# A 26-product scheme over quarters in place of seven products over halves, in the projection of a sandwich block

## The diff under test

The row operand of a pair is cut into 2 x 4 quarters (row tile, quarter of H), the weights into 4 x 4 blocks (quarter of H, 512 columns). The result of a pair is formed from 26 products of one quarter-sized row operand and one quarter-sized weight operand, where the plain way has 32. Each product has 10 steps along H and one bank. A product names its row operand, its weight operand, the earlier product in whose bank it goes on summing (or `None`), and the places of `y` that take the bank's value after it (row tile, column block, sign). So the 26 products form six chains, and the next product of a chain waits until the value before it has been read. VectorE makes 18 row sums for each pair and, in the preparation, 28 weight sums for each of the 10 steps. All 26 weight operands stay in SBUF, and 17 slots hold row quarters and row sums.

```diff
+HQ = HT // 4
+NA4, NVX = 17, 8
...
 PRODUCTS = (
...
+    ("x01", "q12", None, ((0, 2, 1),)),
+    ("s2", "v3", None, ((1, 1, 1), (1, 3, -1))),
+    ("s1", "v10", None, ((0, 3, -1),)),
+    ("s3", "v11", None, ((1, 3, 1),)),
+    ("x13", "q32", None, ((1, 2, 1),)),
+    ("s4", "v9", 1, ((0, 1, -1),)),
+    ("s6", "v12", 3, ((1, 0, 1),)),
+    ("s8", "v6", None, ((0, 0, 1), (0, 3, 1), (1, 0, -1))),
+    ("x02", "v4", 5, ((0, 0, 1), (0, 1, 1))),
+    ("s9", "v5", 6, ((0, 0, -1),)),
+    ("s10", "v25", 4, ((0, 2, -1),)),
+    ("x00", "v28", 8, ((0, 2, 1),)),
+    ("s11", "v1", 9, ()),
+    ("s12", "v20", 0, ((1, 2, -1),)),
+    ("x02", "v16", 12, ((0, 3, -1),)),
+    ("s13", "v22", 13, ((1, 1, -1),)),
+    ("s14", "v13", 2, ((0, 1, 1),)),
+    ("s15", "q01", 15, ((0, 1, 1),)),
+    ("s5", "v27", 10, ((0, 0, -1),)),
+    ("s16", "v2", 16, ((1, 1, -1),)),
+    ("x12", "v7", 7, ((1, 0, 1),)),
+    ("x12", "v18", 19, ()),
+    ("s17", "q00", 18, ((1, 0, 1),)),
+    ("s7", "v23", 20, ((1, 1, 1),)),
+    ("s18", "v14", 21, ((1, 3, 1),)),
+    ("x10", "v26", 23, ((1, 2, 1),)),
 )
+
+ROW_SUMS = (
+    ("s1", "x02", "x03", ALU.add),
+    ("s2", "x13", "s1", ALU.add),
+    ("s3", "x11", "x12", ALU.subtract),
+    ("s4", "x03", "x13", ALU.add),
+    ("s5", "x03", "x00", ALU.subtract),
+    ("s6", "s3", "s5", ALU.subtract),
+    ("s7", "x01", "x11", ALU.add),
+    ("s8", "s7", "x12", ALU.subtract),
+    ("s9", "s8", "x02", ALU.subtract),
+    ("s10", "x13", "s5", ALU.add),
+    ("s11", "x01", "s5", ALU.add),
+    ("s12", "x10", "s7", ALU.subtract),
+    ("s13", "x10", "x11", ALU.subtract),
+    ("s14", "s1", "s13", ALU.add),
+    ("s15", "x00", "s12", ALU.add),
+    ("s16", "x12", "s2", ALU.add),
+    ("s17", "x10", "s10", ALU.subtract),
+    ("s18", "x13", "s13", ALU.subtract),
+)
+
+WEIGHT_SUMS = (
+    (1, "v1", "q10", "q13", "sub"),
+    (2, "v2", "q22", "q21", "sub"),
+    (2, "v3", "q31", "v2", "add"),
+    (2, "v4", "q21", "q31", "sub"),
+    (3, "v5", "q20", "q22", "sub"),
+    (3, "v6", "q10", "v5", "add"),
+    (3, "v7", "q10", "q20", "add"),
+    (3, "v8", "q00", "q30", "add"),
+    (3, "v9", "v8", "v3", "sub"),
+    (4, "v10", "q03", "q33", "neg"),
+    (4, "v11", "q03", "q13", "add"),
+    (4, "v12", "q10", "v11", "sub"),
+    (4, "v13", "q31", "v10", "sub"),
+    (4, "v14", "q31", "q33", "add"),
+    (5, "v15", "v5", "q23", "sub"),
+    (5, "v16", "v15", "v10", "sub"),
+    (5, "v17", "q23", "v2", "sub"),
+    (5, "v18", "v17", "v11", "add"),
+    (6, "v19", "q01", "q11", "add"),
+    (6, "v20", "q12", "v19", "sub"),
+    (6, "v21", "q11", "q12", "sub"),
+    (6, "v22", "v21", "v13", "sub"),
+    (6, "v23", "v19", "v6", "sub"),
+    (7, "v24", "q30", "q32", "sub"),
+    (7, "v25", "q00", "v24", "add"),
+    (7, "v26", "q02", "v20", "add"),
+    (7, "v27", "v12", "v24", "sub"),
+    (7, "v28", "q02", "v25", "sub"),
+)
+
+BLOCKS = ((0, 0), (2, 1), (1, 0), (1, 3), (2, 2), (3, 1), (2, 0), (3, 0), (0, 3), (3, 3), (0, 1), (2, 3), (1, 2), (1, 1), (3, 2), (0, 2))
+OPERANDS = [q for _, q, _, _ in PRODUCTS]
...
+        owed_stores = []
...
+            g, i = divmod(n, 8)
+            for v in owed_stores:
+                store_v(*v)
             slab_ahead(n, 240)
             if n == 0:
+                take_q(0, 0)
                 do("pj_sign", 0)
             do("pj_tern", n)
+            owed_stores = [(g, name) for name in block_names(i) if name in OPERANDS]
             half[0] = True
             yield
             half[0] = False
-            if n % 2:
-                do("pj_sum", n // 2)
+            for at, name, a, b, _ in WEIGHT_SUMS:
+                if at == i:
+                    sum_v(g, name, a, b)
+                    if name in OPERANDS:
+                        owed_stores.append((g, name))
             if n + 1 < 2 * HT:
+                take_q(*divmod(n + 1, 8))
                 do("pj_sign", n + 1)
             yield
-        do("pj_store", HT - 1)
+        for v in owed_stores:
+            store_v(*v)
...
+    def sum_v(g, name, a, b):
+        if any(n not in v_holds or dead(n) for n in v_extra):
+            n = next(n for n in v_extra if n not in v_holds or dead(n))
+            v_extra.remove(n)
+            v_extra.append(n)
+        else:
+            n = next(n for n in range(16) if v_holds[n][0] == g and dead(n))
+        w.v_slot[g, name], w.v_before[g, name] = n, (v_read.get(n), v_stored[n])
+        v_holds[n] = (g, name)
+        do("pj_sum", g, name)
+        for x in (a, b):
+            v_read[w.v_slot[g, x]] = ("pj_sum", g, name)
+        v_read[n] = ("pj_sum", g, name)
+
+    def store_v(g, name):
+        v_stored[w.v_slot[g, name]] += 1
+        do("pj_store", g, name)
...
+    need, first_use = {}, {}
+    for i, (rows_, _, _, _) in enumerate(PRODUCTS):
+        first_use.setdefault(rows_, i)
+    LEAD = 3
+    for name, a, b, _ in reversed(ROW_SUMS):
+        for x in (a, b):
+            if x[0] == "s":
+                first_use[x] = min(first_use.get(x, 99), first_use[name])
+    for name, a, b, _ in ROW_SUMS:
+        for x in (a, b):
+            if x[0] == "x":
+                need[x] = min(need.get(x, 99), first_use[name] - LEAD)
+    for x in first_use:
+        if x[0] == "x":
+            need[x] = min(need.get(x, 99), first_use[x])
+    users_left = collections.Counter()
+    for rows_, _, _, _ in PRODUCTS:
...
+    def take_slot(p, x):
         i, after = slot_free.pop(0)
...
+        w.slot[p, x], w.slot_after[p, x] = i, after
+        mark("slot%d" % i, p, x)
+        rows_used[p, x] = []
+
+    def used(p, x, *u):
+        rows_used[p, x].append(u)
+        if len(rows_used[p, x]) == users_left[x]:
...
+    def a_in(p, x):
+        take_slot(p, x)
+        do("a_in", p, x)
+
+    def a_sum(p, name, a, b):
+        take_slot(p, name)
+        do("a_sum", p, name)
+        used(p, a, "a_sum", p, name)
+        used(p, b, "a_sum", p, name)
+
+    free_banks = []
+    ends = [i for i in range(len(PRODUCTS)) if i not in [q for _, _, q, _ in PRODUCTS]]
+    done_at = [max(i for i, v in enumerate(PRODUCTS) for r, _, _ in v[3] if r == row) for row in range(2)]
+
+    def prod(p, i):
+        x, _, before, reads = PRODUCTS[i]
+        if before is None:
+            n = free_banks.pop(0)
+            w.bank["prod", p, i], w.bank_before["prod", p, i] = n, last.get(n)
+        else:
+            w.bank["prod", p, i] = w.bank["prod", p, before]
+        for r, n, _ in reads:
+            first = not any((r, n) == v[:2] for q in PRODUCTS[:i] for v in q[3])
+            u = ("y_set" if first else "y_add", p, r, n, i)
+            mark(*u)
+            w.y_before[u] = y_last.get((r, n))
+            y_last[r, n] = u
+            if not any((r, n) == v[:2] for q in PRODUCTS[i + 1:] for v in q[3]):
+                mark("y_stat", p, r, n)
+        do("prod", p, i)
+        used(p, x, "prod", p, i)
+        if i in ends:
+            n = w.bank["prod", p, i]
+            last[n] = ("prod", p, i)
+            free_banks.append(n)
+
+    SUMS_AT, LOADS_AT = collections.defaultdict(list), collections.defaultdict(list)
+    for v in ROW_SUMS:
+        SUMS_AT[first_use[v[0]] - LEAD].append(v)
+    for x in sorted(need, key=need.get):
+        LOADS_AT[need[x] - 4].append(x)
+    loads = []
+
+    def rows_at(p, i):
+
+        loads.extend((p, x) for x in LOADS_AT[i])
+        while loads and slot_free:
+            a_in(*loads.pop(0))
+        for name, a, b, _ in SUMS_AT[i]:
+            a_sum(p, name, a, b)
+
+    norms = collections.defaultdict(list)
     def pair(p):
...
+        n = len(PRODUCTS)
+        for i in range(n):
+            rows_at(p, i)
+            if p + 1 < NPR:
+                rows_at(p + 1, i - n)
+            if i in (6, 24):
+                do("res4_in", 2 * p + i // 24)
+            prod(p, i)
+            for v in norms.pop(p * n + i, []):
+                do(*v)
+            for r in range(2):
+                if done_at[r] == i:
+                    final = p + 1 == NPR and r == 1
+                    do("stat4", 2 * p + r)
+                    if final:
+                        do("scale4", 2 * p + r, 2)
+                        do("norm4", 2 * p + r, 2)
+                    else:
+                        norms[p * n + i + 1].append(("scale4", 2 * p + r, 1))
+                        norms[p * n + i + 2].append(("norm4", 2 * p + r, 1))
...
-                    prep_two(0.5 if phase[0] == "abs" else 0.38)
+                    prep_two(0.5 if phase[0] == "abs" else 0.4)
...
+            slot_free += [(i, [("seven", q, NS - 2, 4)]) for i in (*range(9), 13, 14)]
+            slot_free += [(i, [("fc", NF - 1, HT - 1)]) for i in (9, 10, 11, 12, 15, 16)]
+            for i in range(min(LOADS_AT), 0):
+                for x in LOADS_AT[i]:
+                    a_in(0, x)
+            for i in range(23):
+                do("w26_in", i)
...
+    for i in range(23, 26):
+        do("w26_in", i)
+    free_banks += [(ring[0] + i) % 8 for i in range(8)]
```

(149 more changed lines are left out.)

289 lines of the change are left out of this document (110 added, 179 removed).

## The computation

```python
x = x + _layernorm(attn(_layernorm(x), W, b))      # gated scan over time
# ternarize_weight: q * abs_mean, q in {-1, 0, 1} by a threshold of 0.7 * abs_mean
h = jnp.einsum('bsd,hd->bsh', _layernorm(x), ternarize_weight(w_fc))   # D 2048 -> H 5120
h = jnp.square(jax.nn.relu(h))
h = jnp.einsum('bsh,dh->bsd', h, ternarize_weight(w_proj))             # H 5120 -> D 2048
x = x + _layernorm(h)
```

## The kernel as it stood

| | before |
|---|---|
| median of three runs | 3096.24 us |
| the profiled execution | 3107.81 us, span of its slowest core 3106.3 us (cores 3046.7 to 3106.3) |
| TensorE busy | 2997.1 us, 96% of the span, 21060 matmuls |
| VectorE busy | 1643.9 us, 53% |
| ScalarE busy | 1191.2 us, 38% |
| DMA | 562.60 MB, mean 181 GB/s |

### One profiled run, no edit

One profiled execution on the slowest core, in us unless ns is written; L12 is line 12 of the kernel. 1 busy time (PEld: TensorE's weight loads), 2 busy tenths in 40 slices (PEclk: granted clock), 3 DMA queues, 4 the chain that ended last, 5 costly groups with the idle time before them and its releaser, 6 DMA issues.

```text
span 3106.3 us, 55429 instructions; the slowest of 8 cores (3046.7 to 3106.3 us)
## 1 busy us (share of the span) xinstructions
PE 2997.1 (96%) x21060; PEld 2092.9 (67%) x21060; DVE 1643.9 (53%) x2353; ACT 1191.2 (38%) x1871; POOL 324.1 (10%) x518
## 2 busy tenths in 40 slices
PE   6999999988989999999999999999999999999997
PEld 5888888877878854877878778784444444444443
DVE  3355555765766647323667667222544544454454
ACT  4445555544544366554545445331111111111111
POOL 0011111111111111111111111110000000000000
PEclk8889999999999999999999999999999999999999
DMA  8789888888777878565666774219332332333231
GB/s 284 240 229 275 271 251 238 250 210 235 232 222 202 244 259 243 176 170 138 183 190 183 194 200 140 70 56 327 132 116 105 122 118 97 110 126 117 105 116 68
DMA packets 295496, 562.60 MB, mean 181 GB/s; under 512 B 141760, under 2 KB 187968, under 8 KB 281152
## 3 DMA queue, kind: packets, MB, share of 16 engines
q1 hardware_dynamic: 259360, 399.64, 44.9%
q0 software_dynamic: 35872, 159.40, 15.4%
HBM read 372.85 MB, written 154.66 MB: 170 GB/s over the span
## 4 chain that ended last, share of the span: by engine, by line
PE 76%; DMA 9%; DVE 6%; issue 3%; SPq 2%; ACT 2%; POOL 1%; DVEq 0%; ACTq 0%; POOLq 0%
PE psB L1001 15%; PE psA L1001 15%; PE psA L920 13%; PE psA L985 11%; PE psB L985 10%; PE psA L958 7%; DMA xnT<-xn 3%; PE psB L958 3%; DMA slab<-wfc 3%; PE psB L944 2%; SPq L772 1%; DVE st L1064 1%; DVE st L1012 1%; DVE xr L1079 1%; DMA pc<-h_s 1%
## 5 line engine op out<-in xcount | busy, mean ns | idle before, releaser
L920 PE MATMUL psA<-xnT,wt 128*128 128x256 bf16 x8192 | 951.1, 280 | 24.9 <-DMA xnT<-xn 20.9
L920 PEld LDWEIGHTS psA<-xnT,wt 128*128 128x128 bf16 x8192 | 820.6, 100 | 138.6 <-issue 27.0
L1056 DVE TENSOR_TENSOR_SCAN hTr<-gt,hTr 128x256 f32<-128x256 f32 x246 | 181.1, 741 | 355.4 <-ACT hTr L1345 354.5
L1001 PE MATMUL psA<-w,hs 128*128 128x512 fp8e4 x1600 | 351.2, 379 | 1.7 <-DVE hs L1224 1.7
L1001 PE MATMUL psB<-w,hs 128*128 128x512 fp8e4 x1600 | 351.2, 379 | 0.0
L1001 PEld LDWEIGHTS psA<-w,hs 128*128 128x128 bf16 x1600 | 156.5, 98 | 190.7 <-issue 2.2
L1001 PEld LDWEIGHTS psB<-w,hs 128*128 128x128 bf16 x1600 | 156.5, 98 | 188.8
L958 PE MATMUL psA<-xn1T,wq 128*128 128x512 bf16 x1088 | 237.8, 379 | 1.9 <-ACT zb L1418 1.9
L1340 ACT ACTIVATE gt<-psA,bT_sb 128x256 f32<-128x256 f32 x256 | 120.1, 469 | 300.6 <-PE psA L920 283.8
L1363 ACT ACTIVATE slab<-slab 128x1024 f32<-128x1024 f32 x160 | 168.4, 1053 | 105.3 <-DMA slab<-wfc 88.8
L985 PE MATMUL psA<-xn1T,wq 128*128 128x256 bf16 x1792 | 206.2, 273 | 1.3 <-ACT zb L1397 0.9
(11 more groups left out here) (110 smaller groups left out, 3262.7 us busy)
## 6 DMA issues: line engine op xcount, KB each, us to landing
slab<-wfc SPq DMA_DIRECT2D x160, 512.0 KB, 6.9
slab<-wpj SPq DMA_DIRECT2D x160, 512.0 KB, 4.9
pc<-h_s SPq DMA_DIRECT2D x64, 640.0 KB, 5.7
h_s<-hst_b POOLq DMA_DIRECT2D x140, 256.0 KB, 3.3
xr<-x POOLq DMA_DIRECT2D x32, 1024.0 KB, 9.9
x_s<-xr POOLq DMA_DIRECT2D x32, 1024.0 KB, 8.8
xb<-x_s SPq DMA_DIRECT2D x64, 512.0 KB, 4.8
out<-xb POOLq DMA_DIRECT2D x62, 512.0 KB, 3.3
```

Source lines behind the costliest of these rows:

```text
L920: mm = e.matmul(bank[:, role * CHA:(role + 1) * CHA], wt[:, j, role, ct * P:(ct + 1) * P], xnT[k % 2][:, ct, :], start=(ct == 0), stop=(ct ...
L1001: mm = e.matmul(bank, rows[:, ht, :], w7[m, c][:, ht, :], start=(ht == 0), stop=(ht == HH - 1))
L1056: e.tensor_tensor_scan(out=hidden(k, j, 0, CHA), data0=gt[(nth - 1) % 2][:, :], data1=hidden(k, j, 0, CHA), initial=init, op0=ALU.mult, op ...
```

## A guess before measuring

The prediction took TensorE to bound the kernel where the change acts. Its sum was 3096 - 69 (fewer matmuls) + 8 (first pair's stall) + 4 (weight sums) = 3039 us, range 3020 to 3068.

## On the chip

The edit hardly moved the run time (+0.47%).

With the change the kernel takes 3116.8 us (median of 16 runs) beside 3094.15 us for the kernel before (median of 16): the ratio is 1.0047, 95% interval 1.0029 to 1.0066. In some runs the cores of one die ran at a lower clock and took longer; the medians here include these runs, the ratios and all later differences of time do not. The changed kernel is half a per cent slower, although TensorE does 20740 matmuls in place of 21060.

What follows compares the result with a forecast made beforehand.

Steps and rivals of the forecast that it cites:

- 69 us fewer matmuls: Projection, 16 pairs: 260 matmuls a pair instead of 280, 320 fewer at 0.2155 us, 69 us off the path setting the end.
- 8 us more for the first loads: First pair of the projection: loads done near 2157, about 10 us of stall against 1.7 before, entered as 8 us.
- 4 us for the weight sums: Preparation beside the products before the projection: 200 to 280 blocks, 55 us more VectorE work, 4 us allowed.
- VectorE near 40 of 56 us for a pair: Steady projection: row sums and PSUM additions add about 9 us of VectorE work per pair; no time counted.
- The way to a slower kernel that was named: Projection: TensorE waits 1.5 us for queued additions at four places in each of 16 pairs, 96 us, 3135 us; slower: chance 0.04.
- About 10 us of stall in the first pair: Start of the projection: quarter x10 is issued last; the 14th product, due near 2148, needs a sum of it.
- A row sum of 0.75 us: VectorE, each pair: 18 row sums of half the former size, about 0.75 us by halving 1.48, for 5 of 1.48 us.

## Afterwards

### Why the prediction was wrong

The main cause: the 26-product scheme makes 28 weight sums where 20 blocks were summed. VectorE makes them in the same four fc chunks, in the stretches where it also has to add and square the results of the seven products, all in one fixed order. In the three full stretches its work rose from 78 to 82 us to 95 to 97 us, where the products last 98 us; additions came late, and the four stretches took 462.6 us in place of 393. With the DMA transposes replaced by plain copies the four stretches lost 70.5 us as well; with the weight sums then spread over five chunks, every sum, store and wait kept, the stretches lost 12.5 us, and with each larger step of sums also cut in two 2.9 us.

The forecast was a sum: 69 us fewer matmuls, 8 us more for the first loads, 4 us for the weight sums, 3039 us in all. With the 71 us that the weight sums cost in place of the 4, the same sum gives 3106 us; the ratio of 1.0047 is 3111 us on its scale.

- *320 matmuls fewer, 69 us of the projection.* Right. The steady projection ran 1392 matmuls in 300.00 us, without a gap, before and after. The projection fell from 969.0 to 911.6 us, its longer wait in the first pair (11.99 us for 1.72) included.
- *VectorE near 40 of 56 us for a pair, no stall in steady pairs.* Right: 210.51 of 300 us busy, and TensorE 300.00 of 300. The way to a slower kernel that was named, a product waiting in every pair for the additions of its chain, did not occur. The time came out on that side, but from another stage.
- *About 10 us of stall in the first pair, for the row quarter loaded last.* Right, by the mechanism that was named: 11.99 us.
- *A row sum of 0.75 us, half of 1.48.* Slightly off, 0.82 us: the two sizes, 1483 ns for 2560 and 820 ns for 1280 elements, give a fixed part of 157 ns. The Trainium skill, "VectorE: DVE Perf Modes", section on the TRN2 errata, says that a fixed cost for each instruction comes on top of the elements, about 150 cycles at 0.96 GHz; the trace agrees. By the formula of the Trainium skill in that section for an fp32 `tensor_tensor`, (N + 151) / 0.96, 512 elements take 691 ns. The trace agrees, for fp8 too: the weight sums of 128x512 took 688 to 693 ns.
- *4 us for the weight sums.* This is the step that failed: an allowance without a working, and 71 us were measured. VectorE's load was seen, 137 of 200 us, and the extra work was put at 55 us. The work was undersized: before, the 200 blocks took 3.13 us for every five, 125 us in all, since two of three instructions summed two blocks in 1.22 us; the 280 sums of 0.69 us are 193 us, 68 us more. Above all it was held against a mean: those 200 us held two parts with plain products, 55 us in which VectorE had 19 us of work. In the stretches where the sums stand it was at 80 of 98 us already. The work that came on top had no room, and the mean hid that.

The second half of the cause is order. The program gives VectorE one fixed order of work. A step, that is the threshold of half a slab of weights and the sums that follow from it, is up to 5.3 us long, and an addition that TensorE waits for stands behind it. So the loss does not follow the work in a stretch: in the last of the four VectorE had 63.4 us of it, hardly more than before the change (62.2), and 14.4 us were lost. With six whole steps of each chunk placed in the plain products in place of three, and 86 to 89 us of VectorE's work left in the first three stretches, 64 us were lost (part of it a new wait behind the moved steps); with the sums spread over five chunks and cut, and 73 to 78 us of work, 2.9. TensorE met this directly and by way of ScalarE: of its 49 us of waits 27 were for VectorE's additions, 22 for copies and relus of ScalarE, which itself waited for VectorE.

The waits over the shared buffer slots were the rival. With them taken away, and the work kept, 32 us were still lost, 29 of them in the three full stretches (57 with the waits in) and 3 in the last (13); making the sums narrow, with the waits kept, lost 12 us. With the sums spread over five chunks they came to 108 us, for 79 in the changed kernel, and the stretches lost 12.5 us; cut as well, sums waited 65 us for stores (33 in the changed kernel) and the stretches lost 2.9. They make a crowded stretch worse, by about half in the full ones and by most of the loss in the last; they are not what crowds it.

Part of the loss is the clock: 22 of the 71 us are matmuls that ran at a mean granted clock of 0.94 to 0.95 in place of 1.00, after TensorE had waited. After a wait of 4.75 us, 16 matmuls took 3.22 us, elsewhere 1.91 us; the two levels are 1.2 and 2.4 GHz. The Trainium skill, "TensorE: Matmul & The Clock Gate", section "What's actually happening", says that the throttled state is the default and activity releases it; the trace agrees in that the stretches without waits show 1.00 throughout. With the spread and cut weight sums the clock stayed at 1.00.

What stays open: how much of the 38 us that the stretches got back without the slot waits belongs to each of them (signs, sums, stores), and how much to the 29 us for which the sums had stood for the results that they read; all were taken away together. The changed kernel was never run with its steps cut and nothing else moved, so what the cutting alone would give back is not shown; beside the moved steps it took the loss from 64 to 47 us.

### What to carry to other kernels

Price added work on an engine in the stretch in which it will stand, and against what else that engine owes there: VectorE at 137 of 200 us looked free, and at 80 of 98 us, in order with the additions of the main product, it was nearly full. A scheme with fewer products pays in sums, and the sums for weights that are made only once can cost more than the products save if they are crowded beside another stage. Spread such work over all the time there is and cut it into pieces shorter than the slack of the consumer; and when moving it, look at what the place it moves to must finish next, since six steps in a gap that looked empty held up the next stretch by 7 us.

### What was not expected of the hardware

Replacing the 60 DMA transposes of row tiles by plain copies of the same bytes, which leaves the rows unturned, took the ratio from 1.0047 to 0.9851, some 60 us, most of it ahead of the fc chunks: on the profiled cores these began at 1029 us in place of 1080. In the kernel before, three of these transposes held the DMA queue for 13.37 us, and the next slab load stood behind them. Which of the two, the queue or the transfers, makes the 60 us was not tested.
